# Adding the skip D*x on VectorE and multiplying by the gate on POOL in a pipelined state-space block

## The chip, the cores and the metric

The kernel runs on one core of a Trainium2 chip. The time is device time in microseconds of that core, the median of three runs; smaller is better.

## The reference, cut to what matters

A residual layer-norm block with a selective state-space mixer, followed by a residual layer-norm block with a mixture of eight experts (two chosen per token). The input is 4 sequences of 1024 tokens with 128 features, in float32. Of the mixer, this is what the change concerns:

```
hstate = dA * hstate + dBx
y_t = jnp.einsum('bhdn,bhn->bhd', hstate, C_t)
...
y = y + Dp * xc
y = y * jax.nn.silu(z)
out = jnp.einsum('blhe,hed->blhd', y, W_out)
```

There are 8 heads with 32 inner channels each, so 256 channels, and 16 states per channel. Dp is one number per channel, and xc and z are per channel and token.

## The kernel before, in words

**Tiling and stages.** The tokens are cut into 8 chunks of 512; two chunks make a sequence, and the second takes over the state of the first. The 256 channels of a chunk are two tiles T=0 and T=1 of 128 partitions. Each chunk goes through three stages, each a step apart: stage A (norm, convolution, projections, softplus), stage B (32 scans, i = 0 to 31, each over 128 partitions = 8 channels x 16 states), stage C (output projection, second norm, router, experts), and stage C reaches over two steps. One step thus works on up to four chunks: `ca` in A, `cb` in B, `cc` in the first half of C and `cd` in the second half. The function `steps` writes out the first and last steps and loops over the middle ones.

**Order.** Each engine runs its own list in order. The list is written by hand: in each step a loop over i (or j = 2i, 2i+1 on VectorE) asks, at each place, what the tables PE_AT, ACT_AT, DVE_AT, POOL_AT, SP_AT and the lists ROUTE_AT to ADD_LAST put there. A wait at the head of a list therefore stops everything behind it on that engine.

**A scan step i of chunk cb.** SyncE fetches two rows of 512 values per partition from a DRAM buffer into a ring of 8 (`fetch`, 512 KB as it lands, which waits for the scan 7 before it); ScalarE makes the decay exp in place (L467), three places ahead; VectorE multiplies the drive into one of three PSUM banks (`drives`, L744) and scans (`scan`, L763); POOL multiplies the state by C (`product`, L399); TensorE sums four products at a time into the bank `ps_y` (`y_group`, L592 to L600), four groups for each channel tile.

**The y bank and the gate.** `y_group` starts each of the two channel tiles with a matmul of a diagonal matrix `skip` (built in the set-up, L971) with xc, which puts D*x in the bank (L595), and the products are added to it. When the last of the four groups is there, `gate` on VectorE (L797 to L803) reads the bank, multiplies by silu(z) from `sz` and writes `yg`. For T=0 this is at j=42 of the step in which the chunk is in B; for T=1 it is at j=11 of the next step, where the last group (g=7) is run by TensorE at i=4. TensorE waits for the gate before it begins the next tile's group in the same bank (L594).

**Around the second gate.** TensorE at i=5 has the output projection `out` (L684 to L690, 8 matmuls of 128x128 that the profile shows as 16 records), which waits for both gates; behind it are the second half of the convolution (`in1`), y group 0 of the next chunk (i=6), `in2`, the transposes `turn2` (i=9) and the router (`route`, i=10). VectorE at j=14 has `x2` (L900), which waits for `out`; behind it the statistics of the second norm (L780, L783, L786), and further drives and scans. POOL at i=5 has the inverse deviation `rstd2` (L430), which waits for these statistics; ScalarE normalizes (L477) and copies the transposes (L523); VectorE takes the router's result at j=22 (`top`, L837).

Of the kernel before, what the change touches and what calls it, by code (L numbers as in the profile page):

```python
# [28 lines left out]
ALU = mybir.AluOpType  # L29
# [3 lines left out]
P = 128  # L33
# [33 lines left out]
DVE_AT = dict(stat0=0, stat1=1, stat2=2, dt0=33, dt1=38, gate0=42, gate1=11, x2=14, cstat0=14, cstat1=15,  # L67
              cstat2=15)

POOL_AT = dict(rstd=0, mul0=18, mul1=25, rstd2=5)  # L70

SP_AT = dict(xt=11, store=13, residual=19, spread00=17, spread10=21, spread01=24, spread11=31)

# [45 lines left out]
def build(nc, x, consts, chan, w_in, cw, w_dt, a_log, w_r, b_r, w_1, b_1, w_2, b_2, out):  # L119
# [3 lines left out]
    with ctx:  # L123
        def sb(name, shape, dt=F32):
            return ctx.enter_context(nc.sbuf_tensor(name, shape, dt))
# [24 lines left out]
        wbc = sb("wbc", [P, 2, NT, N, H])  # L150
        wdtr = sb("wdtr", [P, NT, 32])
        wdt = sb("wdt", [64, NT, DT, H])
        skip = sb("skip", [P, NT, P])
        wout = sb("wout", [P, NT, H, DH])
        ones = sb("ones", [1, P])
        minus_half = sb("minus_half", [P, TT])
# [89 lines left out]
        s_pr = sem("product_ready")  # L246
        s_ca = sem("carry_ready")
        s_y = sem("y_groups")
        s_yg = sem("y_gated")

        s_xr = sem("xres_loaded")
# [137 lines left out]
        @block.gpsimd  # L389
        def _(pool):  # L390
            def product(c, i, par):
                n = DI * c + i
                pool.wait_ge(s_h, n + 1)
                if i % NS == 0:

                    nonneg(pool, s_y, NR * c + i // NS - 1)
                if i == 0:
                    pool.wait_ge(s_c, c + 1)
                pool.tensor_tensor(prod[:, n_mod(i), :], state[:, n_mod(i), :], cmat[:, par, :],  # L399
                                   ALU.mult).then_inc(s_pr, 1)  # L400

            def step(ca, cb, cc, cd, par):
                bpar = 1 - par
                for i in range(DI):
                    if cb is not None:
                        product(cb, i, bpar)
                        if bpar == 0 and i % NS == NS - 1:

                            g = i // NS
                            r = n_mod(i - NS + 1)  # L410
                            pool.tensor_copy(carry[:, NS * g:NS * g + NS],
                                             state[:, r:r + NS, TOK - 1]).then_inc(s_ca, 1)
                    if cd is not None:
                        stage_c(cd, DI + i)
                    if cc is not None:
                        stage_c(cc, i)
                    if ca is not None:
                        if i == POOL_AT["rstd"]:
                            pool.wait_ge(s_st, 10 * ca + 10)
                            inverse_std(var, neg_m, rstd, shift, s_rs, ca)  # L420
                        for T in range(NT):
                            if i == POOL_AT[f"mul{T}"]:
                                pool.wait_ge(s_dt, 2 * ca + T + 1)
                                nonneg(pool, s_wr[1][T], 16 * ca)
                                pool.tensor_tensor(val[:, 1, T, :], val[:, 0, T, :], xc[:, par, T, :],  # L425
                                                   ALU.mult).then_inc(s_dx, 1)

            def inverse_std(v, nm, r, sh, done, c):

                pool.tensor_tensor(r[:, :], v[:, :], minus_half[:, :], ALU.pow).then_inc(done, 1)  # L430
                pool.wait_ge(done, 2 * c + 1)
                pool.tensor_tensor(sh[:, :], nm[:, :], r[:, :], ALU.mult).then_inc(done, 1)

            def add_expert(c, e):
                pool.wait_ge(s_sc, E * c + e + 1)
                if e == 0:
                    pool.wait_ge(s_x2, c + 1)
                    nonneg(pool, s_out, 16 * c)
                else:
                    pool.wait_ge(s_ad, 1 + E * c + e)  # L440
                before = acc if e > 0 else x2
                pool.tensor_tensor(acc[:, :, :], scaled[e % 2][:, :, :], before[:, :, :], ALU.add).then_inc(s_ad, 1)  # L442

            def stage_c(c, i):
                if i == POOL_AT["rstd2"]:
                    pool.wait_ge(s_st2, 10 * c + 10)
                    inverse_std(varc, neg_mc, rstdc, shiftc, s_rs2, c)
                for e in range(E):
                    if i == expert_slots(c)[3][e]:
                        add_expert(c, e)  # L450

            pool.wait_ge(s_half, 1)
            steps(pool, step)
# [132 lines left out]
        def _(pe):  # L586
# [3 lines left out]
            def y_group(c, g, par):  # L590

                q = g % NQ  # L592
                if q == 0:
                    nonneg(pe, s_yg, 2 * c + g // NQ)  # L594
                    pe.matmul(ps_y[:, :], skip[:, g // NQ, :], xc[:, par, g // NQ, :], start=True, stop=False)  # L595
                pe.wait_ge(s_pr, DI * c + NS * g + NS)
                for s in range(NS):
                    mm = pe.matmul(ps_y[32 * s:32 * s + 32, :], ysel[:, q, :], prod[:, n_mod(NS * g + s), :],  # L598
                                   start=False, stop=(q == NQ - 1))
                mm.then_inc(s_y, 1)  # L600

            def project(weights, rhs, bank, done=s_ta):
# [133 lines left out]
        def _(dve):  # L736
# [57 lines left out]
                dve.scalar_tensor_tensor(out=val[:, 0, T, :], in0=ps_ab[par][:, :], scalar=0.0, in1=soft[:, :],  # L794
                                         op0=ALU.max, op1=ALU.add).then_inc(s_dt, 1)

            def gate(c, T, par):  # L797

                dve.wait_ge(s_y, NR * c + NQ * (T + 1))
                dve.wait_ge(s_sz, 2 * c + 2)  # L800
                if T == 0:
                    nonneg(dve, s_op, c)
                dve.tensor_tensor(yg[:, T, :], ps_y[:, :], sz[:, par, T, :], ALU.mult).then_inc(s_yg, 1)  # L803

            def split_b2():

# [86 lines left out]
            def stage_c(c, j, par):  # L893

                if j == DVE_AT["gate1"]:
                    gate(c, 1, par)
                if j == DVE_AT["x2"]:
                    dve.wait_ge(s_op, c + 1)
                    dve.wait_ge(s_xr, 16 * (c + 1))
                    dve.tensor_tensor(x2[:, :, :], ps_c[1][:, :].rearrange("p (t d) -> p t d", t=TT),  # L900
                                      xres[:, :, :], ALU.add).then_inc(s_x2, 1)
                if j == DVE_AT["cstat0"]:
                    dve.wait_ge(s_x2, c + 1)
                    stats(x2, st6c, mvc, varc, neg_mc, s_st2, c, 0)
                if j == DVE_AT["cstat1"]:
                    stats(x2, st6c, mvc, varc, neg_mc, s_st2, c, 1)
                if j == DVE_AT["cstat2"]:
                    stats(x2, st6c, mvc, varc, neg_mc, s_st2, c, 2)
                for k in range(R_STEPS):
                    if j == ROUTE_AT[k]:  # L910
                        routing(c, k)

            def step(ca, cb, cc, cd, par):
                bpar = 1 - par
                for j in range(2 * DI):
# [7 lines left out]
                    if cb is not None:  # L923
# [2 lines left out]
                        if j % 2 == 1:  # L926
                            scan(cb, i, bpar)
                        if j == DVE_AT["gate0"]:
                            gate(cb, 0, bpar)
                    if ca is not None and j == 2 * DI - 2:  # L930
                        drives(ca, 0, par)
                    if isinstance(cb, int) and cb == 0 and j == 2 * DI - 3:
# [20 lines left out]
            for T in range(NT):  # L953
                for b in range(2):
# [13 lines left out]
                                         scalar=cst[0:64, K_ONE:K_ONE + 1],  # L968
                                         in1=wdt[:, T, :, :].rearrange("p d h -> p (d h)"),
                                         op0=ALU.mult, op1=ALU.add)  # L970
                dve.tensor_scalar(skip[:, T, :], ident, chn[:, C_DP + T:C_DP + T + 1], None, ALU.mult)  # L971
                last = dve.tensor_tensor(
                    wout[:, T, :, :],
                    chn[:, C_WO + T * DH:C_WO + (T + 1) * DH].unsqueeze(1).to_broadcast([P, H, DH]),
# [70 lines left out]
```

## Time and profile before

| | us |
|---|---|
| median of 3 runs | 700.14 (695.83 to 712.05) |
| the profiled execution | 705.66 |
| its span in the trace | 703.9 |
| VectorE busy | 534.5 (76%) |
| TensorE busy | 560.0 (80%) |
| ScalarE busy | 444.3 (63%) |
| POOL busy | 443.8 (63%) |

The shares are averages over a start with little work, seven full or nearly full steps of about 70 us, and an end of about 50 us in which only the last chunk's experts are left. The difference between the execution's own time and its span, 1.8 us, lies around what the trace shows.

### The profile page before, as it was taken

To read this page: it belongs to the slowest core of one execution; us is meant where nothing else is said; L and a number is where in the kernel's file an instruction comes from. 1 tells how busy PE (TensorE), PEld (TensorE's weight loads), DVE (VectorE), ACT (ScalarE), POOL (GpSimd) and SP (SyncE) were. 2 spreads that over 40 slices of the span, in tenths; PEclk is the share of its full clock that TensorE was granted. 3 is DMA by queue.
4 is the path that set the end of the run, shared out by engine and by line. 5 is a ranking of instruction groups with operands and counts; after the bars stand their busy time and mean duration, and the time that the engine had idled before them with its cause. 6 is when DMAs were issued, how large, how long until landed. Compare 5 with 4: busy or idle time off the path is not lost. (4 is left out here: it accounts for less than half of the span.)

```text
span 703.9 us, 9394 instructions
## 1 busy us (share of the span) xinstructions
PE 560.0 (80%) x2448; PEld 272.9 (39%) x2448; DVE 534.5 (76%) x883; ACT 444.3 (63%) x870; POOL 443.8 (63%) x404
## 2 busy tenths in 40 slices
PE   1654654199999889989968989898998895899697
PEld 0212111043554345435542545243543452355364
DVE  3018778989999997999588989789798979886300
ACT  2434643458787867787557867686768775376254
POOL 0016456556897688768666879477875887578123
PEclk9966857598999899999989999889999998699799
DMA  6059999999999999999999999999999999792000
GB/s 203 0 138 242 235 245 253 253 250 249 275 287 268 217 259 281 264 223 254 258 231 229 224 257 250 238 244 251 251 242 249 257 267 283 217 231 61 15 1 16
DMA packets 56888, 152.50 MB, mean 217 GB/s; under 512 B 5806, under 2 KB 19270, under 8 KB 56838
## 3 DMA queue, kind: packets, MB, share of 16 engines
q1 hardware_dynamic: 56838, 151.96, 88.0%
q8 instruction: 15, 0.25, 0.2%
q14 instruction: 35, 0.29, 0.2%
HBM read 141.46 MB, written 10.49 MB: 216 GB/s over the span
## 5 line engine op out<-in xcount | busy, mean ns | idle before, releaser
L399 POOL TENSOR_TENSOR prod<-state,cmat 128x512 f32<-128x512 f32 x256 | 322.8, 1275 | 130.0 <-DVE state L763 100.0
L467 ACT ACTIVATE rows<-rows,neg_a 128x512 f32<-128x512 f32 x256 | 178.6, 720 | 94.5 <-DMA rows<-spread 87.9
L744 DVE TENSOR_TENSOR ps_dr<-rows,ps_ab 128x512 f32<-128x512 f32 x256 | 173.7, 679 | 29.5 <-DMA rows<-spread 13.0
L763 DVE TENSOR_TENSOR_SCAN state<-rows,carry,ps_dr 128x512 f32<-128x512 f32 x128 | 162.7, 1272 | 9.1 <-ACT rows L467 7.7
L763 DVE TENSOR_TENSOR_SCAN state<-rows,ps_dr 128x512 f32<-128x512 f32 x128 | 155.0, 1211 | 12.6 <-ACT rows L467 11.5
L656 PE MATMUL ps_c<-xn2T,w 128*128 128x512 f32 x224 | 129.4, 662 | 16.6 <-ACT hid L503 16.5
L675 PEld LDWEIGHTS ps_c<-w,hid 128*128 128x128 f32 x896 | 113.4, 194 | 36.1 <-issue 36.1
L675 PE MATMUL ps_c<-w,hid 128*128 128x128 f32 x896 | 124.3, 284 | 0.0
L503 ACT ACTIVATE hid<-ps_c,b 128x512 f32<-128x512 f32 x112 | 77.0, 688 | 50.0 <-PE ps_c L656 49.7
L598 PE MATMUL ps_y<-prod,cst 128*32 128x512 f32 x512 | 79.0, 693 | 7.3 <-POOL prod L399 7.3
L442 POOL TENSOR_TENSOR acc<-scaled,acc 128x512 f32<-128x512 f32 x56 | 71.3, 1273 | 19.1 <-ACT scaled L513 17.2
L513 ACT ACTIVATE scaled<-ps_c,gates 128x128 f32<-128x128 f32 x224 | 63.9, 369 | 14.6 <-PE ps_c L675 14.4
L604 PE MATMUL ps_ab<-xnT,wtap 128*128 128x512 f32 x128 | 65.0, 654 | 4.2 <-ACT xnT L472 2.6
L656 PEld LDWEIGHTS ps_c<-xn2T,w 128*128 128x128 f32 x224 | 36.5, 200 | 52.2 <-ACT hid L503 30.5
L425 POOL TENSOR_TENSOR val<-val,xc 128x512 f32<-128x512 f32 x16 | 20.3, 1271 | 36.0 <-DVE val L794 36.0
L604 PE MATMUL ps_ab<-xc,wbc 128*128 128x512 f32 x64 | 35.8, 687 | 8.8 <-DVE val L794 8.1
L604 PEld LDWEIGHTS ps_ab<-xnT,wtap 128*128 128x128 f32 x128 | 25.5, 210 | 39.4 <-issue 28.3
L794 DVE SCALAR_TENSOR_TENSOR val<-ps_ab,soft 128x512 f32<-128x512 f32 x16 | 10.9, 682 | 37.8 <-ACT soft L497 37.8
L614 PE MATMUL ps_ab<-cst,xn 128*128 128x128 f32 x32 | 6.3, 332 | 39.3 <-ACT xn L477 25.4
L670 PE MATMUL ps_c<-b_split,sel_e 24*128 24x512 bf16 x56 | 22.0, 392 | 16.2 <-ACT scaled L513 16.2
L604 PE MATMUL ps_ab<-xnT,wdt 64*128 64x512 f32 x32 | 24.1, 841 | 12.2 <-ACT xnT L573 7.1
L483 ACT ACTIVATE cv<-ps_ab,chn 128x512 f32<-128x512 f32 x16 | 11.0, 687 | 34.7 <-PE ps_ab L604 34.7
(102 smaller groups left out, 485.2 us busy)
## 6 DMA issues: line engine op xcount, KB each, us to landing
rows<-spread SPq DMA_DIRECT2D x256, 512.0 KB, 10.0
spread<-val SPq DMA_DIRECT2D x32, 256.0 KB, 9.7
xt<-x_in SPq DMA_DIRECT2D x8, 256.0 KB, 6.2
xres<-x_in SPq DMA_DIRECT2D x8, 256.0 KB, 9.3
block_out<-acc SPq DMA_DIRECT2D x8, 256.0 KB, 2.4
w<-w_in SPq DMA_DIRECT2D x1, 1024.0 KB
cw_b<-conv_w_in SPq DMA_DIRECT2D x1, 512.0 KB, 4.0
cst<-consts_in SPq DMA_DIRECT2D x1, 158.0 KB, 2.6
```

Source lines behind the costliest of these rows:

```text
L399: pool.tensor_tensor(prod[:, n_mod(i), :], state[:, n_mod(i), :], cmat[:, par, :], ALU.mult).then_inc(s_pr, 1)
L442: pool.tensor_tensor(acc[:, :, :], scaled[e % 2][:, :, :], before[:, :, :], ALU.add).then_inc(s_ad, 1)
L467: act.activation(rows[:, i % AHEAD, 0, :], rows[:, i % AHEAD, 0, :], ACT.Exp, scale=neg_a[:, d:d + 1]).then_inc(s_de, 1)
L503: act.activation(hid[:, e % 2, half, :], hidden_bank(c, half)[:, :], ACT.Relu, bias=b1[:, 2 * e + half:2 * e + half + 1]).then_inc(s_re1, 1)
L513: op = act.activation(scaled[e % 2][:, t, :], out_bank(c, e)[:, t * P:(t + 1) * P], ACT.Copy, scale=gates[:, t, e:e + 1])
L598: mm = pe.matmul(ps_y[32 * s:32 * s + 32, :], ysel[:, q, :], prod[:, n_mod(NS * g + s), :], start=False, stop=(q == NQ - 1))
L604: mm = pe.matmul(bank[:, :], a, b, start=(j == 0), stop=(j == len(weights) - 1))
L656: pe.matmul(hidden_bank(c, half)[:, :], w1[:, e, half * P:(half + 1) * P], xn2T[:, :], start=True, stop=True).then_inc(s_l1, 1)
L670: pe.matmul(bank[:, :].rearrange("p (t d) -> p t d", t=TT), sel_e[:, e, :], b2_split[:, :].unsqueeze(1).to_broadcast([3 * E, TT, P]), star ...
L675: mm = pe.matmul(bank[:, t * P:(t + 1) * P], hid[:, e % 2, half, t * P:(t + 1) * P], w2[:, e, half, :], start=False, stop=(t == TT - 1 and ...
L744: dve.tensor_tensor(ps_dr[i % DRB][:, :], rows[:, i % AHEAD, 1, :], ps_ab[par][:, :], ALU.mult).then_inc(s_dr, 1)
L763: dve.tensor_tensor_scan(state[:, n_mod(i), :], rows[:, i % AHEAD, 0, :], ps_dr[i % DRB][:, :], initial, ALU.mult, ALU.add).then_inc(s_h, 1)
```

## The change

The matmul with the diagonal goes, and the diagonal with it. VectorE, where it read the bank for the gate, now computes xc * D + y (`add_skip`, a scalar_tensor_tensor whose scalar is a column of `chn`) and writes it to `yg`. POOL then multiplies `yg` by `sz` in place (`gate`). POOL's places are i=21 for T=0, behind the product of that place, and i=5 for T=1, behind the product of i=5 and ahead of `rstd2`. A new semaphore `y_skipped` is raised by VectorE; TensorE waits for it, where it waited for the gate, before it begins a tile's sums in the bank; `out` still waits for `y_gated`, which POOL now raises.

```
-POOL_AT = dict(rstd=0, mul0=18, mul1=25, rstd2=5)
+POOL_AT = dict(gate0=21, gate1=5, rstd=0, mul0=18, mul1=25, rstd2=5)
...
+        s_ys = sem("y_skipped")
...
+                    if cb is not None and i == POOL_AT["gate0"]:
+                        gate(cb, 0, bpar)
                     if cd is not None:
                         stage_c(cd, DI + i)
                     if cc is not None:
+                        if i == POOL_AT["gate1"]:
+                            gate(cc, 1, par)
                         stage_c(cc, i)
...
+            def gate(c, T, par):
+                pool.wait_ge(s_ys, 2 * c + T + 1)
+                pool.wait_ge(s_sz, 2 * c + 2)
+                pool.tensor_tensor(yg[:, T, :], yg[:, T, :], sz[:, par, T, :], ALU.mult).then_inc(s_yg, 1)
...
                 if q == 0:
-                    nonneg(pe, s_yg, 2 * c + g // NQ)
-                    pe.matmul(ps_y[:, :], skip[:, g // NQ, :], xc[:, par, g // NQ, :], start=True, stop=False)
+                    nonneg(pe, s_ys, 2 * c + g // NQ)
                 pe.wait_ge(s_pr, DI * c + NS * g + NS)
                 for s in range(NS):
                     mm = pe.matmul(ps_y[32 * s:32 * s + 32, :], ysel[:, q, :], prod[:, n_mod(NS * g + s), :],
-                                   start=False, stop=(q == NQ - 1))
+                                   start=(q == 0), stop=(q == NQ - 1))
...
-            def gate(c, T, par):
+            def add_skip(c, T, par):
 
                 dve.wait_ge(s_y, NR * c + NQ * (T + 1))
-                dve.wait_ge(s_sz, 2 * c + 2)
                 if T == 0:
                     nonneg(dve, s_op, c)
-                dve.tensor_tensor(yg[:, T, :], ps_y[:, :], sz[:, par, T, :], ALU.mult).then_inc(s_yg, 1)
+                dve.scalar_tensor_tensor(out=yg[:, T, :], in0=xc[:, par, T, :],
+                                         scalar=chn[:, C_DP + T:C_DP + T + 1], in1=ps_y[:, :],
+                                         op0=ALU.mult, op1=ALU.add).then_inc(s_ys, 1)
...
-                dve.tensor_scalar(skip[:, T, :], ident, chn[:, C_DP + T:C_DP + T + 1], None, ALU.mult)
```

## Rows read from the trace of the kernel before

**Rows 1.** The page: busy time; DMA by slice; then one full step's window.
```profile
PE 560.0 (80%) x2448; PEld 272.9 (39%) x2448; DVE 534.5 (76%) x883; ACT 444.3 (63%) x870; POOL 443.8 (63%) x404
...
DMA  6059999999999999999999999999999999792000
...
276.00:346.00 70.00, 63.83 (x302) 32.15 (x304) 65.14 (x103) 53.04 (x105) 53.59 (x47) 0.98 1.01 253
```

**Rows 2.** Groups by line, by form: busy us, mean ns; idle before, releaser.
```profile
L399 POOL TENSOR_TENSOR prod<-state,cmat 128x512 f32<-128x512 f32 x256 | 322.8, 1275 | 130.0 <-DVE state L763 100.0 <-PE ps_y L598 29.7
...
L595 PE MATMUL ps_y<-xc,skip 128*128 128x512 f32 x32 | 16.8, 608 | 0.2 <-DVE yg L803 0.2
...
L425 POOL TENSOR_TENSOR val<-val,xc 128x512 f32<-128x512 f32 x16 | 20.3, 1271 | 36.0 <-DVE val L794 36.0
...
L794 DVE SCALAR_TENSOR_TENSOR val<-ps_ab,soft 128x512 f32<-128x512 f32 x16 | 10.9, 682 | 37.8 <-ACT soft L497 37.8
...
L803 DVE TENSOR_TENSOR yg<-ps_y,sz 128x512 f32<-128x512 f32 x16 | 10.7, 671 | 7.0 <-PE ps_y L598 7.0
```

**Rows 3.** Timeline, VectorE, chunk 2: the gate T=1 and x2 (start, us).
```profile
287.78 0.66 DVE L803 TENSOR_TENSOR yg<-ps_y,sz 128x512 f32<-128x512 f32 x1
...
290.73 0.67 DVE L900 TENSOR_TENSOR x<-ps_c,xres 128x512 f32<-128x512 f32 x1
```

**Rows 4.** Timeline, POOL, same stretch: the products of i=2 to 5.
```profile
284.81 4.97 POOL L399 TENSOR_TENSOR prod<-state,cmat 128x512 f32<-128x512 f32 x4
```

**Rows 5.** Timeline, TensorE, same stretch: the output projection and the convolution behind it.
```profile
288.57 2.05 PE L688 MATMUL ps_c<-wout,yg 128*128 128x128 f32 x16 [0.19 <-DVE yg L803]
290.45 3.60 PE L604 MATMUL ps_ab<-xnT,wtap 128*128 128x512 f32 x8
```

**Rows 6.** Timeline, ScalarE, same stretch: the second normalization.
```profile
295.76 1.65 ACT L477 ACTIVATE xn<-x,shiftc,rstdc 128x128 f32<-128x128 f32 x4 [0.38 <-POOL shiftc L432]
```

**Rows 7.** Timeline, POOL and VectorE: products ahead of x2, x2 of chunks 1, 3, 7.
```profile
214.06 2.50 POOL L399 TENSOR_TENSOR prod<-state,cmat 128x512 f32<-128x512 f32 x2
...
364.95 2.52 POOL L399 TENSOR_TENSOR prod<-state,cmat 128x512 f32<-128x512 f32 x2
...
217.18 0.69 DVE L900 TENSOR_TENSOR x<-ps_c,xres 128x512 f32<-128x512 f32 x1
...
369.06 0.69 DVE L900 TENSOR_TENSOR x<-ps_c,xres 128x512 f32<-128x512 f32 x1 [1.06 <-PE ps_c L688]
...
653.90 0.69 DVE L900 TENSOR_TENSOR x<-ps_c,xres 128x512 f32<-128x512 f32 x1 [2.14 <-PE ps_c L688]
```

**Rows 8.** Timeline, ScalarE and VectorE, chunks 4 and 5: waits ahead of the router's result.
```profile
450.81 0.72 ACT L467 ACTIVATE rows<-rows,neg_a 128x512 f32<-128x512 f32 x1 [1.89 <-DMA rows<-spread]
...
453.50 0.19 DVE L837 TENSOR_REDUCE top<-ps_c 128x4 f32<-128x32 f32 x1 [3.26 <-PE ps_c L703]
...
526.93 0.72 ACT L467 ACTIVATE rows<-rows,neg_a 128x512 f32<-128x512 f32 x1 [0.95 <-DMA rows<-spread]
```

**Rows 9.** Waits of VectorE's scans in total, times, longest; TensorE's timeline at the skip.
```profile
DVE state L763 <- ACT rows L467: 19.1, 10, 3.3
...
407.97 1.02 PE L595 MATMUL ps_y<-xc,skip 128*128 128x512 f32 x2
408.92 1.06 PE L598 MATMUL ps_y<-prod,cst 128*32 128x512 f32 x8
```

**Rows 10.** TensorE's timeline after two gaps, and windows around them (PEclk third from last).
```profile
257.02 1.12 PE L656 MATMUL ps_c<-xn2T,w 128*128 128x512 f32 x2 [2.75 <-ACT hid L503]
483.24 1.12 PE L656 MATMUL ps_c<-xn2T,w 128*128 128x512 f32 x2 [2.86 <-ACT hid L503]
...
256.00:258.00 2.00, 0.98 (x3) 0.51 (x4) 2.00 (x3) 2.00 (x6) 1.52 (x3) 1.00 1.10 251
...
486.00:488.00 2.00, 2.00 (x10) 0.14 (x2) 2.00 (x3) 0.19 (x1) 0.40 (x1) 0.50 1.04 281
```

More of the change, by code:

```diff
@@ L152, in build @@
         wdt = sb("wdt", [64, NT, DT, H])
-        skip = sb("skip", [P, NT, P])
         wout = sb("wout", [P, NT, H, DH])
@@ L895, in stage_c @@
                 if j == DVE_AT["gate1"]:
-                    gate(c, 1, par)
+                    add_skip(c, 1, par)
                 if j == DVE_AT["x2"]:
@@ L928, in step @@
                         if j == DVE_AT["gate0"]:
-                            gate(cb, 0, bpar)
+                            add_skip(cb, 0, bpar)
                     if ca is not None and j == 2 * DI - 2:
```

## The prediction

> **What bounds the kernel now.** I read the page's busy times first, then a window over one full step, then the timelines of the engines around the two gates, then the waits. Over the span no engine is full, but in the step from 276 to 346 us VectorE is busy for 65.14 of 70 us, TensorE for 63.83, POOL for 53.59, and the DMA share is 1.01 [rows 1]. So in a full step VectorE has about 5 us of idle time, TensorE 6, and the transfers are always under way. VectorE's list is the spine: each fetch waits for a scan of seven places before it, each product of POOL for a scan. What delays VectorE in the middle of a step delays the next fetches, unless VectorE would have waited there anyway. The change is therefore to be priced at the places where VectorE waits.
>
> **TensorE's part.** 16 matmuls with the diagonal go, 16.8 us busy in the trace [rows 2]. On the queue each takes the distance to the next matmul's start, 408.92 - 407.97 = 0.95 us [rows 9], so 15.2 us of TensorE's time, two per chunk. The one for T=1 of the chunk before (g=4, i=22) lies in the packed run of expert matmuls late in a step. There ScalarE waits for TensorE's hidden sums, the decays behind them in its list come late, and a scan waits: VectorE's scans lose 19.1 us in 10 waits, up to 3.3 us, to ScalarE's decays [rows 9]. I count five of these ten as standing behind this run, one in each of the steps that hold experts and scans with a long wait, and give each back 0.95 us: -4.75 us. The other matmul (g=0, i=6) lies between `out` and the transposes for the router. The transposes wait for ScalarE's normalization, and that for POOL (0.38 us [rows 6]), so TensorE is there before its data and only waits longer: nothing. What each removed matmul may be worth is bounded by 0 and 0.95 us.
>
> **VectorE's part.** 16 gates of 0.671 us become 16 scalar_tensor_tensor [rows 2]. The nearest row is the softplus one, also with one operand in PSUM and one in SBUF: 0.682 us [rows 2]. That is +0.2 us in sum, on VectorE's path. The trace does not show this form with a column as scalar at this size. Below, I see no gain, as the same number of elements is read and written; above, two passes instead of one would be +0.67 us each, 10.7 us in sum, and I take the row and not this. VectorE no longer waits for `sz`, which was ready anyway.
>
> **POOL's part.** 16 multiplications, both inputs in SBUF: the row of the same shape is L425 with 1.271 us, the products have 1.275 [rows 2]. That is 20.3 us more for POOL, which stands at 53.59 of 70 in a full step [rows 1] and spends 130.0 us of the span waiting before products, 100.0 of it for scans [rows 2]. A multiplication at i=21 (T=0) goes into these waits: the products behind it start up to 1.3 us later and catch up, and nobody waits for this half of `yg` before the next step. Zero; if POOL had no such idle time, up to 1.27 us for each of eight chunks, 10 us. It also stands ahead of mul1 (i=25), for which SyncE's spread at i=31 waits, six places later.
>
> The Trainium skill's GPSIMD Engine Reference, section Engine selection, speaks against this part: it gives elementwise work on a tile to VectorE and calls GpSimd about twice slower for two inputs, and its table has the ratio 1.96. By that an estimate is 0.671 x 1.96 = 1.32 us, where the trace has 1.271 [rows 2]; over the eight second gates the sum would differ by 0.4 us.
>
> **The second gate, which is the dear one.** For T=1 the path was: VectorE's gate, TensorE's `out`, VectorE's x2, with two other operations of VectorE between. In chunk 2 it fits without a gap: the gate starts at 287.78, `out` at 288.57, x2 at 290.73 with no wait [rows 3, 5]. Now POOL's multiplication comes between, and it stands behind the product of i=5 in POOL's list. POOL works off the products of i=2 to 5 from 284.81 to 289.78 [rows 4], later than the gate ends on VectorE. So the multiplication runs from 289.78 to 291.05; `out` takes 2.05 us [rows 5] and ends at 293.1; x2 starts 2.4 us later than 290.73. VectorE stands still in that time, with the statistics, further drives and scans behind x2. TensorE stands in front of `out`, with the convolution's second half [rows 5], the next y group and the transposes behind it; POOL's `rstd2` stands behind its gate but waits for VectorE's statistics anyway. All move together, so the chain from x2 to the router's result moves by the same amount.
>
> The same sum for the others. Chunk 1: products end at 216.56, the gate at 217.83, `out` at 219.9, x2 was at 217.18: 2.7 [rows 7]. Chunk 3: 367.47, 368.74, 370.8, and x2 had itself waited, to 369.06: 1.75 [rows 7]. The pattern of products alternates with the chunk, so I take 2.4 for chunks 2, 4 and 6 and 2.7 for 1 and 5. In the first chunk's step no experts hold up POOL, and in chunk 7, where x2 waited 2.14 us for `out` [rows 7], nothing else is running: 1.27 each. Sum: 7.2 + 5.4 + 1.75 + 2.5 = 16.9 us.
>
> Part of it was waited for anyway. In chunk 4 VectorE waited 3.26 us for the router's result, and ahead of it ScalarE had stood 1.89 us at a decay until its rows landed [rows 8]. Those rows were asked for before x2, so they land as before, and a chain that comes 2.4 us later loses only 0.5. In chunk 5 the same wait is 0.95 [rows 8]. That takes off 2.85 us and leaves 14.05.
>
> **Sum.** 14.05 + 0.2 - 4.75 = 9.5 us, on the profiled execution 705.66 + 9.5 = 715.2 (1.8 us of the 705.66 lie outside its span). That execution was 5.5 us above the median of 700.14, within the spread shown (695.83 to 712.05), so for the median I give 700.14 + 9.5, rounded 709.
>
> **Rivals.**
>
> *The transfers hide it.* The DMA share is 1.01 in a full step [rows 1]. If the transfers set the pace, a stop of VectorE in the middle only lets the ring refill, as in chunk 4, and a step does not get longer. For it: the waits of rows 8, and nines in nearly all slices of the DMA row [rows 1]. Against it: the ring holds eight rows, SyncE asks for the next only after a scan, and in chunk 2 VectorE has no idle time at x2. Then the 14.05 us shrink to about 1.3 for the last chunk, where no transfers are left, and the saving stands: 1.3 + 0.2 - 4.75 = -3, so 697. This is the rival that ends on the other side, not slower. It decides if the step's end is set by landings in the new trace.
>
> *TensorE is the bound.* With 63.83 of 70 us [rows 1] it is close. If all of the 15.2 us counted and the second gate hid, 685. Against it: it stands before its data at both ends of the removed matmul of i=6.
>
> *The clock falls at the new gap.* TensorE would idle some 2.4 us ahead of `out` in each middle step. In the trace one gap of 2.75 us was followed by a granted clock of 1.00 and one of 2.86 us by 0.50, that is 1.2 in place of 2.4 GHz, in the window of 486 to 488 us [rows 10]. So it may go either way. If it falls, the 3.60 us of the convolution [rows 5] become up to 7.2, ScalarE's copy of it stands ahead of the normalization in its list, and of the 3.6 us all but the 0.38 us that ScalarE waits for POOL [rows 6] come on the path: about 3.2 in each of six steps, if every gap does it 19 us, so 728; with half of them 719.
>
> The Trainium skill's TensorE: Matmul & The Clock Gate, section HAM oscillation, describes this: a wait that recurs in every turn of a loop can put the array back to the slow clock in every turn. By that rule the time would be the 728 of this rival; the trace agrees at the one gap and not at the other.
>
> **How the numbers follow.** The forecast, a second gate that is only partly hidden: 0.58, at 709, its own range 703 to 715. The transfers hide it: 0.19, at 697. TensorE is the bound: 0.04, at 685. The clock falls at some or all gaps: 0.15, at 719 to 728. The rest, 0.04, for a dearer operation of VectorE or POOL (up to 10 us more). The range that holds 8 in 10 reaches from 696 to 720. A measurement of this kernel tells about 2% from no change, that is below 686 or above 714. Slower by over 2%: all of the clock's case, most of the rest and a little over a tenth of the forecast, 0.25. Faster by over 2%: 0.04. Within: 0.71.
>
> **What would show it.** Right: x2 with a wait of about 2 us for `out` in most chunks, `out` waiting for `yg` of POOL, the products ahead of POOL's gate ending after VectorE's add; the add near 0.68 us, POOL's gate near 1.27; TensorE busy some 15 us less, and the waits of scans for decays a little less than 19.1 us. Wrong: x2 without a wait, or with it but the router's result no later against the step's start; a span that does not grow although x2 waits; or a granted clock that falls right after the gate in most steps. If the add takes over 1 us, VectorE's term was mis-sized.

## The result, and the profile after

In the first comparison the changed kernel takes 716.39 us (713.08 to 724.5, four executions) where the kernel before takes 704.94 (695.83 to 712.05, four): a ratio of 1.0215 with an interval of 1.0151 to 1.0278. That is 15 us longer (1.0215 - 1 = 0.0215 of 704.94 is 15.2; the interval's ends give 10.6 and 19.6). In a second comparison it takes 719.72 where the kernel before takes 706.24: 1.025 (1.017 to 1.0329), which is 17.7 us (12.0 to 23.2). The ratios leave disturbed executions out, so that they are not the plain quotients of the medians, which differ by 11.45 and 13.48 us. The forecast was 9.5 us longer and within 2%; what came is slower by about 2%, with the bound of 2% inside both intervals. The forecast's 709 stood on the median of three, 700.14; with a fourth execution that median is 704.94, so 4.8 of the 7.4 us between 709 and 716.39 lie in where it started from. The 9.5 us are the figure to hold against 15.2 and 17.7.

The profiled execution of the changed kernel took 713.08 us with a span of 711.3; it is the shortest of its four. Its page, the line of busy times:

```profile
PE 554.0 (78%) x2416; PEld 272.1 (38%) x2416; DVE 534.7 (75%) x881; ACT 443.7 (62%) x870; POOL 462.9 (65%) x420
```

Against [rows 1], TensorE has 32 records and 6.0 us less, and POOL 16 instructions and 19.1 us more. The diagonal took 16.8 us [rows 2], and VectorE's sum is unchanged, so TensorE has lost less than what was taken away: something else on it has become longer. The groups by line and form (busy us, mean ns; idle before, releaser) show what:

```profile
L612 PE MATMUL ps_ab<-xnT,wtap 128*128 128x512 f32 x128 | 67.4, 674 | 4.2 <-ACT xnT L481 2.6 <-ACT cv L492 1.6
...
L435 POOL TENSOR_TENSOR yg<-yg,sz 128x512 f32<-128x512 f32 x16 | 20.4, 1272 | 0.9 <-DVE yg L810 0.9
...
L696 PE MATMUL ps_c<-wout,yg 128*128 128x128 f32 x128 | 20.7, 328 | 17.8 <-POOL yg L435 17.8
...
L810 DVE SCALAR_TENSOR_TENSOR yg<-xc,chn,ps_y 128x512 f32<-128x512 f32 x16 | 11.7, 728 | 7.5 <-PE ps_y L606 7.5
```

POOL's multiplication takes 1.272 us, as forecast. VectorE's add takes 0.728, not 0.682. The output projection is the same 128 records as before, but has 20.7 us of busy time; in the kernel before the eight of 1.95 to 2.05 us, of which [rows 5] have one, make 16.0. From the kernel before, the group and two waits (engine and line, what it waited for: us in total, times, longest):

```profile
L688 PE MATMUL ps_c<-wout,yg 128*128 128x128 f32 x128 | 16.0, 278 | 3.0 <-DVE yg L803 3.0
...
DVE top L837 <- PE ps_c L703: 21.3, 8, 7.4
...
DVE x L900 <- PE ps_c L688: 4.8, 4, 2.1
```

The waits of the changed kernel, in the same form:

```profile
DVE x L909 <- PE ps_c L696: 24.5, 8, 3.7
...
DVE top L846 <- PE ps_c L711: 18.8, 8, 7.4
PE ps_c L696 <- POOL yg L435: 17.8, 7, 4.5
...
DVE state L771 <- ACT rows L476: 12.7, 9, 3.1
...
DVE ps_dr L752 <- DMA rows<-spread: 9.7, 16, 1.8
```

x2 waited for `out` for 4.8 us in the kernel before, and waits for 24.5 now: 19.7 more, where the prediction had 16.9. The wait for the router's result (`top`) was 21.3 and is 18.8; scans waited for decays 19.1 us [rows 9] and now 12.7; drives waited for their rows 13.0 and now 9.7.

The timeline of chunk 2 is the passage that the prediction worked out from [rows 3 to 5] (start, us; in brackets the idle time ahead and its releaser):

```profile
285.49 4.95 POOL L399 TENSOR_TENSOR prod<-state,cmat 128x512 f32<-128x512 f32 x4
...
288.46 0.71 DVE L810 SCALAR_TENSOR_TENSOR yg<-xc,chn,ps_y 128x512 f32<-128x512 f32 x1
...
290.41 1.26 POOL L435 TENSOR_TENSOR yg<-yg,sz 128x512 f32<-128x512 f32 x1
...
291.80 2.75 PE L696 MATMUL ps_c<-wout,yg 128*128 128x128 f32 x16 [2.74 <-POOL yg L435]
...
294.34 4.61 PE L612 MATMUL ps_ab<-xnT,wtap 128*128 128x512 f32 x8
...
294.58 0.69 DVE L909 TENSOR_TENSOR x<-ps_c,xres 128x512 f32<-128x512 f32 x1 [3.03 <-PE ps_c L696]
...
305.83 0.19 DVE L846 TENSOR_REDUCE top<-ps_c 128x4 f32<-128x32 f32 x1 [1.70 <-PE ps_c L711]
```

VectorE's add ends at 289.17, but POOL is with its products until 290.44 (285.49 + 4.95); its multiplication runs to 291.67, and only then does `out` begin. `out` takes 2.75 us and not 2.05, the convolution's second half behind it 4.61 and not 3.60 [rows 5]. Windows of two microseconds, four there and one each of chunks 4 and 5, say why (busy time of TensorE, its weight loads, VectorE, ScalarE and POOL; then the granted clock, which is the share of TensorE's full clock that the profile shows as allowed, DMA share and GB/s):

```profile
290.00:292.00 2.00, 0.20 (x1) 0.21 (x2) 1.55 (x2) 1.11 (x2) 1.66 (x2) 1.00 1.06 274
292.00:294.00 2.00, 2.00 (x15) 2.00 (x15) 0.00 (x0) 0.72 (x1) 0.00 (x0) 0.74 1.05 262
294.00:296.00 2.00, 2.00 (x5) 1.01 (x5) 1.38 (x5) 0.00 (x0) 0.00 (x0) 0.50 1.04 262
296.00:298.00 2.00, 2.00 (x6) 0.97 (x5) 1.75 (x7) 0.00 (x0) 0.00 (x0) 0.91 0.81 219
...
448.00:450.00 2.00, 2.00 (x9) 1.77 (x9) 0.33 (x1) 0.72 (x1) 0.00 (x0) 0.51 1.05 242
...
522.00:524.00 2.00, 1.93 (x17) 1.93 (x18) 0.00 (x0) 0.72 (x1) 0.02 (x1) 1.00 1.05 252
```

TensorE stands for 2.74 us, and while `out` runs the granted clock falls from 1.00 to 0.50, from 2.4 to 1.2 GHz. The last two windows are those of `out` in chunk 4, where it is 0.51, and in chunk 5, where it stays at 1.00; in chunks 1 and 6 it falls to 0.50 as well, and in chunk 3 it doesn't. The same passage of all eight chunks, from the timelines of the two kernels:

| chunk | x2 waited, before | after | more | forecast | gap ahead of `out`, after | `out`, after |
|---|---|---|---|---|---|---|
| 0 | 1.41 | 1.71 | 0.30 | 1.27 | none | 2.05 |
| 1 | 0 | 3.41 | 3.41 | 2.7 | 2.66 | 2.53 |
| 2 | 0 | 3.03 | 3.03 | 2.4 | 2.74 | 2.75 |
| 3 | 1.06 | 2.92 | 1.86 | 1.75 | 0.62 | 2.05 |
| 4 | 0 | 3.75 | 3.75 | 2.4 | 2.75 | 3.46 |
| 5 | 0.23 | 2.78 | 2.55 | 2.7 | 2.33 | 2.05 |
| 6 | 0 | 3.47 | 3.47 | 2.4 | 4.53 | 3.78 |
| 7 | 2.14 | 3.48 | 1.34 | 1.27 | 2.21 | 2.05 |

In chunks 3, 5 and 7, where `out` kept its 2.05 us, the wait grew by 5.75 us in sum and the forecast was 5.72. In chunks 1, 2, 4 and 6 it grew by 13.66 and the forecast was 9.9; in those four `out` is 4.3 us longer than 2.05 each would make it. So the shortfall of this sum lies where the clock fell; chunk 0, with 0.30 for a forecast 1.27, goes the other way.

### The profile page after: what moved, and what is told of

Same layout as the page of the kernel before. It is cut to its first block and busy times, and to the rows that moved or that the text cites. A ratio compares the mean times of both kernels' runs of the same rounds, so it can differ in the third digit from the quotient of the medians.

```text
span 711.3 us, 9360 instructions
## 1 busy us (share of the span) xinstructions
PE 554.0 (78%) x2416; PEld 272.1 (38%) x2416; DVE 534.7 (75%) x881; ACT 443.7 (62%) x870; POOL 462.9 (65%) x420
## 5 line engine op out<-in xcount | busy, mean ns | idle before, releaser
L664 PE MATMUL ps_c<-xn2T,w 128*128 128x512 f32 x224 | 131.2, 670 | 13.4 <-ACT hid L512 13.1
L522 ACT ACTIVATE scaled<-ps_c,gates 128x128 f32<-128x128 f32 x224 | 63.8, 369 | 12.7 <-PE ps_c L683 12.4
L612 PE MATMUL ps_ab<-xnT,wtap 128*128 128x512 f32 x128 | 67.4, 674 | 4.2 <-ACT xnT L481 2.6
L439 POOL TENSOR_TENSOR rstdc<-varc,minus_half 128x4 f32<-128x4 f32 x8 | 8.1, 1017 | 49.7 <-DVE neg_mc L795 49.7
L678 PE MATMUL ps_c<-b_split,sel_e 24*128 24x512 bf16 x56 | 21.7, 388 | 16.6 <-ACT scaled L522 15.1
```

What stands on the lines that cost most here:

```text
L522: op = act.activation(scaled[e % 2][:, t, :], out_bank(c, e)[:, t * P:(t + 1) * P], ACT.Copy, scale=gates[:, t, e:e + 1])
L612: mm = pe.matmul(bank[:, :], a, b, start=(j == 0), stop=(j == len(weights) - 1))
L664: pe.matmul(hidden_bank(c, half)[:, :], w1[:, e, half * P:(half + 1) * P], xn2T[:, :], start=True, stop=True).then_inc(s_l1, 1)
L678: pe.matmul(bank[:, :].rearrange("p (t d) -> p t d", t=TT), sel_e[:, e, :], b2_split[:, :].unsqueeze(1).to_broadcast([3 * E, TT, P]), star ...
```

## The experiments

All ratios are to the kernel before, run beside each kernel on the same chip. Where a diff has no other note it is against the changed kernel.

**The second gate back on VectorE.** The add stays, and VectorE multiplies T=1 itself, right behind the add; POOL keeps T=0.

```
-                        if i == POOL_AT["gate1"]:
-                            gate(cc, 1, par)
...
+                if T == 1:
+                    dve.wait_ge(s_ys, 2 * c + 2)
+                    dve.wait_ge(s_sz, 2 * c + 2)
+                    dve.tensor_tensor(yg[:, 1, :], yg[:, 1, :], sz[:, par, 1, :], ALU.mult).then_inc(s_yg, 1)
```

> The changed kernel with the multiplication of T=1 taken off POOL: VectorE adds the skip and multiplies right behind it, POOL keeps the multiplication of T=0, and no matmul with the diagonal comes back. Theory: the price of the change is x2 waiting for POOL at the second gate (24.5 us of waits in the changed kernel, 4.8 before), and the relief of the scans' waits for decays (19.1 to 12.7 us) comes from the matmul that TensorE no longer runs late in the step. Then x2's waits fall back to about 5 us, the scans' waits stay at 12 to 14, VectorE pays 8 x 0.68 = 5.4 us and 16 x 0.06 = 1.0 for the longer add, and the time is the kernel before's within 1% (ratio 0.99 to 1.00). Rival: the relief came from VectorE's stop at x2, in which the ring of rows refills. Then the scans' waits go back to about 19 us, and the ratio is 1.01. If POOL's wait is not the price, the ratio stays at 1.02.

Measured: 1.0145 (1.0078 to 1.0212), a miss. The wait of x2 is back near the kernel before's, as expected (6.0 us), and the scans wait 16.7 us for decays, between what the theory and its rival had; so the time had to be elsewhere. VectorE's new multiplication is 1152 ns in the mean, and the timeline (POOL, VectorE and TensorE, chunks 2, 4 and 7) shows a pattern:

```profile
283.02 4.95 POOL L399 TENSOR_TENSOR prod<-state,cmat 128x512 f32<-128x512 f32 x4
...
286.74 1.78 DVE L814 TENSOR_TENSOR yg<-yg,sz 128x512 f32<-128x512 f32 x1
...
288.65 3.05 PE L694 MATMUL ps_c<-wout,yg 128*128 128x128 f32 x16 [2.06 <-DVE yg L814]
...
435.43 4.95 POOL L399 TENSOR_TENSOR prod<-state,cmat 128x512 f32<-128x512 f32 x4
...
439.15 1.78 DVE L814 TENSOR_TENSOR yg<-yg,sz 128x512 f32<-128x512 f32 x1
...
651.59 2.70 POOL L449 TENSOR_TENSOR acc<-scaled,acc 128x512 f32<-128x512 f32 x2
...
655.11 0.69 DVE L814 TENSOR_TENSOR yg<-yg,sz 128x512 f32<-128x512 f32 x1
```

In chunks 2 and 4 the multiplication ends 0.55 us after POOL's run of products ends (283.02 + 4.95 = 287.97 and 286.74 + 1.78 = 288.52; 440.38 and 440.93). In chunk 7 POOL's latest instruction, an addition of the experts' sums, has ended at 654.29, before the multiplication starts, and the same instruction takes 0.69. The Trainium skill's page SBUF — State Buffer, section Who interferes with whom, says that VectorE's second SBUF input comes through a read interface which it shares with GpSimd, and calls that sharing an "exclusive lock". The trace agrees: in all seven chunks in which POOL is running a product when VectorE's multiplication starts, the multiplication ends 0.55 us after that product. It goes the other way too: in chunks 1, 3, 5 and 6 POOL's next product takes 1.72 us in place of 1.27. In chunk 2 the delay opens a gap of 2.06 us ahead of `out`, and `out` takes 3.05 us: this kernel is no free gate, and it can't say what POOL's detour costs.

**Only T=0 changed.** The T=1 half is as before (diagonal, gate on VectorE); T=0 has the add on VectorE and the multiplication on POOL, and the diagonal at i=6 is gone.

```
-                pool.wait_ge(s_ys, 2 * c + T + 1)
+                pool.wait_ge(s_ys, c + 1)
...
+                    if g // NQ == 1:
+                        pe.matmul(ps_y[:, :], skip[:, :], xc[:, par, 1, :], start=True, stop=False)
...
+                if T == 1:
+                    dve.wait_ge(s_sz, 2 * c + 2)
+                    dve.tensor_tensor(yg[:, 1, :], ps_y[:, :], sz[:, par, 1, :], ALU.mult).then_inc(s_yg, 1)
+                    return
...
```

> Only T=0 as in the change; T=1 as in the kernel before, with its diagonal matmul at i=22 and its gate on VectorE. Theory: the POOL multiplication at i=21 hides in POOL's waits, and the T=0 matmul at i=6 stood where TensorE waits anyway, so nothing happens: ratio 0.995 to 1.005, x2's waits about 5 us, the scans' waits for decays about 19 us. Rival: the multiplication at i=21 holds up the products behind it; then the ratio is 1.005 to 1.015 with longer waits of TensorE for products.

Measured: 1.0031 (0.9982 to 1.0081). x2 waits 4.5 us, as in the kernel before. So the T=0 half neither costs nor saves anything that this measures; it could be 5.7 us at most by the interval's end, and the greater part of the 15 us stands at T=1. Two waits of this trace serve further down: with x2 as before, the scans wait 25.1 us for decays, and VectorE 19.1 us for the router's result.

**POOL's second gate ahead of the product of i=5.** Nothing else changes than its place in POOL's list.

```
                 for i in range(DI):
+                    if cc is not None and i == POOL_AT["gate1"]:
+                        gate(cc, 1, par)
...
-                        if i == POOL_AT["gate1"]:
-                            gate(cc, 1, par)
```

> The changed kernel with POOL's second multiplication put ahead of the product of i=5 instead of behind it. Theory: part of the wait at x2 is POOL's queue, one product of 1.27 us; the output projection starts about 1.2 us earlier in the six middle chunks, x2's waits fall from 24.5 us to about 16, and the time falls by 4 to 8 us against the changed kernel (ratio about 1.01). Rival: POOL's queue is not what holds it (the add itself or a slow clock of TensorE is): waits of x2 stay above 22 us and the ratio at 1.02.

Measured: 1.0111 (1.0051 to 1.0171), about half of the price, though this interval and the two of the changed kernel overlap a little. The waits:

```profile
DVE x L909 <- PE ps_c L696: 14.8, 8, 3.5
...
PE ps_c L696 <- POOL yg L435: 11.3, 6, 4.0
```

x2 waits 10 us less than in the changed kernel. The gaps ahead of `out` are 0.86 to 1.59 us in chunks 1, 2, 4 and 5, and there it takes 2.05; only in chunk 6, behind a gap of 3.98, does it take 3.78. So in these waits POOL's queue ahead of the gate is paid twice, as time and through the clock.

**The late matmul kept.** The matmul with the diagonal for T=1 (g=4, i=22) runs again and is then overwritten by the first product sum, so it takes its time and adds nothing.

```
...
+                    if g in (4,):
+                        pe.matmul(ps_y[:, :], skip[:, g // NQ, :], xc[:, par, g // NQ, :], start=True, stop=True)
...
```

> The changed kernel with the diagonal's matmul for T=1 still run at i=22 (its sum is overwritten by the y group behind it, so it is load and nothing else). Theory: the relief of the scans' waits comes from this matmul's absence, 0.95 us in five steps or more; then the scans' waits for decays go from 12.7 back to 17 or more, and the time rises by about 5 us over the changed kernel (ratio about 1.03). Rival: the relief comes from the ring refilling while VectorE stands at x2; then the scans' waits stay at 12 to 14 and the time stays (ratio 1.02).

Measured: 1.03 (1.024 to 1.036). Against 1.0215 and 1.025 this is 0.5 to 0.85%, 3.5 to 6.0 us, with the forecast's 4.75 in the middle. But the intervals overlap, so that nothing at all is not excluded either. The expectation had the scans' waits for decays rise from 12.7 to 17 or more, and they are 21.3 us; that tells nothing, because the changed kernel's second trace, further down, has 20.8 without this matmul.

**A filler ahead of `out`.** TensorE gets two matmuls of 128x512 on data that are there anyway, written to the bank that `out` then overwrites, ahead of its wait for the gate. The gate comes no earlier.

```
+                    nonneg(pe, s_sc, E * c)
+                    if isinstance(c, int):
+                        pe.wait_ge(s_w2, 16 * FFN)
+                    for _ in range(2):
+                        pe.matmul(ps_c[1][:, :], win2[:, 2, :],
+                                  w1[:, 0:2, :].rearrange("p e h -> p (e h)"), start=True, stop=True)
                     pe.wait_ge(s_yg, 2 * c + 2)
-                    nonneg(pe, s_sc, E * c)
```

> The changed kernel with two matmuls of 128x512 on constants put ahead of the output projection, into the bank that it then overwrites; TensorE would otherwise idle there for POOL's gate. They take 1.9 us of the 2.7 us of idle time. Theory: the output projection's longer records (20.7 us busy against 16.0 before) and the longer convolution behind it come from a clock that falls in that idle time; with the filler the projection's busy time goes back to 16 to 17 us, x2's waits fall from 24.5 us by 3 to 5, and the time falls by 2 to 5 us against the changed kernel (ratio 1.014 to 1.018). Rival: the clock is not part of the price; then x2's waits stay or grow by the filler's overhang in chunks where TensorE was late, and the ratio is 1.02 or more.

Measured: 1.014 (1.0064 to 1.0216). The waits, and the timeline of the same passage of chunk 2:

```profile
DVE x L914 <- PE ps_c L701: 20.8, 8, 3.7
...
PE ps_c L701 <- POOL yg L435: 5.4, 5, 2.3
```

```profile
288.94 0.71 DVE L815 SCALAR_TENSOR_TENSOR yg<-xc,chn,ps_y 128x512 f32<-128x512 f32 x1
...
290.91 1.27 POOL L435 TENSOR_TENSOR yg<-yg,sz 128x512 f32<-128x512 f32 x1
...
292.23 2.05 PE L701 MATMUL ps_c<-wout,yg 128*128 128x128 f32 x16 [0.96 <-POOL yg L435]
...
294.32 0.69 DVE L914 TENSOR_TENSOR x<-ps_c,xres 128x512 f32<-128x512 f32 x1 [2.28 <-PE ps_c L701]
```

POOL's multiplication starts 1.97 us after VectorE's add does, as in the changed kernel (1.95), but TensorE's idle time ahead of `out` is 0.96 us, `out` has its 2.05 again, and x2 waits 2.28 us, 0.75 less. Of all eight chunks only chunk 6 still has a long `out` (3.31, behind a gap of 2.32). The group of `out` is back at 17.6 us from 20.7, the convolution at 63.0 from 67.4. The wait of x2 is 16.0 us more than in the kernel before (20.8 - 4.8), where the forecast at full clock had 16.9; 1.26 of the 16.0 are chunk 6's. In time this is 0.75 to 1.1% against the two runs of the changed kernel, 5 to 8 us; the intervals overlap, so the traces carry this and the times only agree.

**The sum written back to the bank.** As the first experiment, but for T=1 VectorE's add writes its sum into the bank, and the multiplication reads it there, so that only one of its inputs is in SBUF; TensorE's next sums wait for that multiplication. Against the first experiment's kernel:

```
-                    nonneg(pe, s_ys, 2 * c + g // NQ)
+                    if g == 0:
+                        nonneg(pe, s_yg, 2 * c)
+                    else:
+                        pe.wait_ge(s_ys, 2 * c + 1)
...
+                total_y = ps_y[:, :] if T == 1 else yg[:, 0, :]
-                dve.scalar_tensor_tensor(out=yg[:, T, :], in0=xc[:, par, T, :],
+                dve.scalar_tensor_tensor(out=total_y, in0=xc[:, par, T, :],
...
-                    dve.tensor_tensor(yg[:, 1, :], yg[:, 1, :], sz[:, par, 1, :], ALU.mult).then_inc(s_yg, 1)
+                    dve.tensor_tensor(yg[:, 1, :], ps_y[:, :], sz[:, par, 1, :], ALU.mult).then_inc(s_yg, 1)
```

> As the experiment with the second gate on VectorE, but the sum of y and skip is written back into its PSUM bank and multiplied from there, so that VectorE's second operation reads one operand from PSUM and one from SBUF, as the gate of the kernel before. In that experiment this operation, with both operands in SBUF, took 1.15 us in the mean (0.69 to 1.78). Theory: it was slowed by POOL running at the same time; with one operand in PSUM it takes 0.67 to 0.70 us each time, VectorE saves some 3.8 us, and the ratio falls from 1.0145 to about 1.005 to 1.01. Rival: the slowness is that of an operation right behind the one whose result it reads; then it stays above 1 us and the ratio at 1.0145.

Measured: 0.9961 (0.9914 to 1.0009), clear of the changed kernel's intervals and better than the 1.005 to 1.01 expected. The groups:

```profile
L812 DVE SCALAR_TENSOR_TENSOR ps_y<-xc,chn,ps_y 128x512 f32<-128x512 f32 x8 | 5.8, 728 | 7.6 <-PE ps_y L607 7.6
...
L818 DVE TENSOR_TENSOR yg<-ps_y,sz 128x512 f32<-128x512 f32 x8 | 5.5, 691 | 0.3
```

The multiplication is at 691 ns although POOL runs beside it, and it still reads what the instruction ahead of it has just written: so the first experiment's 1152 ns were not that dependence. x2 waits 5.5 us. VectorE has one operation more at the second gate than the kernel before, some 6 us over the eight chunks, and the time is still not longer. It is the best version of this study, level with the kernel before and 18 to 20 us below the changed kernel (1.0215 and 1.025 less 0.9961, of 705). From the first experiment's kernel to this one it is 1.8%, some 13 us (5 to 21 by the intervals' ends, on two chips), of which the shorter multiplication explains 3.7 (9.2 to 5.5 us) and POOL's four longer products there, 0.45 us each, at most 1.8; where the rest lies stays open.

**POOL's gate in halves.** The third experiment's kernel with the add and the multiplication for T=1 in two halves of 256 tokens, and `out` beginning on the first. Against that kernel:

```
+                for k in range(T + 1):
+                    a, b = k * TOK // (T + 1), (k + 1) * TOK // (T + 1)
+                    pool.wait_ge(s_ys, 3 * c + T + k + 1)
+                    pool.tensor_tensor(yg[:, T, a:b], yg[:, T, a:b], sz[:, par, T, a:b], ALU.mult).then_inc(s_yg, 1)
...
+                        if t == TT // 2:
+                            pe.wait_ge(s_yg, 3 * c + 3)
...
```

> As the experiment with POOL's gate ahead of the product, and the second add and its gate cut in halves of 256 tokens, so that the output projection begins when the first half is gated. Theory: what is left of the wait at x2 (14.8 us in that experiment, 4.8 in the kernel before) is the chain add, gate, projection; with halves it is 0.6 to 0.9 us shorter per chunk, x2's waits are 8 to 10 us, and the ratio falls from 1.011 to about 1.003 (0.998 to 1.007). Rival: the fixed part of each operation eats it, two halves of POOL take more than 1.5 us together; then the ratio stays at 1.01.

Measured: 1.0006 (0.9948 to 1.0063), x2 waits 10.2 us in sum. So the work may lie on POOL at no measurable loss, if POOL comes to it at once and TensorE starts on half of it. A half takes POOL 725 ns of the whole's 1269, and VectorE 461 of 738. The second half begins a little before the first ends, so by busy time over the eight chunks the halves are paid with 0.14 us per chunk on POOL (11.3 us for 10.2) and 0.11 on VectorE (6.8 for 5.9).

**A y group moved ahead of `out`.** The seventh kernel with the next chunk's first y group in TensorE's gap instead of behind the projection.

```
+                        if i == PE_AT["out"]:
+                            y_group(cb, 0, bpar)
-                        if i >= Y_AT and (i - Y_AT) % NS == 0:
+                        if i > Y_AT and (i - Y_AT) % NS == 0:
```

> As the halves, and the first y group of the next chunk (i=6) moved ahead of the output projection in TensorE's list, where it fills the wait for the gate. Theory: about 1 us of TensorE's work behind the projection moves into its idle time; x2's waits stay or fall slightly, the transposes waited for ScalarE anyway, so the ratio is that of the halves within 0.003, with a higher clock if the idle time was what made it fall. Rival: the group waits for products that POOL has not made yet, or for the add, and pushes the projection back; then x2's waits grow by up to 1 us per chunk and the ratio by 0.005 to 0.01.

Measured: 1.0107 (1.0037 to 1.0176), the rival of the expectation. TensorE's wait for POOL falls from 7.6 to 1.5 us, and x2's rises from 10.2 to 14.1: the gap is filled with work that itself waits for products and pushes the projection back. Less idle time of TensorE, and a longer kernel, by intervals that overlap a little.

**The changed kernel again**, because the scans' wait for decays in its first trace, 12.7 us, could be a gain or chance.

> The changed kernel itself, unaltered, to size its price. By the waits of its first trace the sum is: x2's waits +19.7 us, the longer add +1.0, the router's waits -2.5, the scans' waits for decays -6.4, the drives' waits for rows -3.3, so +8.5 us, ratio 1.012. By the first comparison of times it is 1.0215, about 15 us. Theory: the relief in the first trace (12.7 us of scans' waits for decays) was that of one lucky execution, and the price lies at 1.018 to 1.024, with scans' waits nearer to 16 us in a second trace. Rival: the trace's sum is right and the ratio comes to 1.010 to 1.014.

Measured: 1.025 (1.017 to 1.0329), just above the theory's 1.018 to 1.024. Its waits:

```profile
DVE x L909 <- PE ps_c L696: 25.8, 8, 4.2
DVE state L771 <- ACT rows L476: 20.8, 10, 5.0
PE ps_c L696 <- POOL yg L435: 20.0, 8, 4.5
```

What the change makes at the second gate is there again (25.8 for x2, and `out` at 3.38 to 3.78 us in chunks 2, 4, 5 and 6); the low wait for decays is not. One trace can't size that wait: two executions of one kernel differ by 8 us in it. In this trace the gap of 2.67 us in chunk 1 left `out` at 2.05, and one of 2.07 in chunk 5 was followed by 3.38: the length of the gap alone does not decide it.

**The sixth kernel with its multiplication in halves**, `out` beginning on the first.

```
+                    for k in range(2):
+                        a, b = k * TOK // 2, (k + 1) * TOK // 2
+                        dve.tensor_tensor(yg[:, 1, a:b], ps_y[:, a:b], sz[:, par, 1, a:b], ALU.mult).then_inc(s_yg, 1)
...
```

> As the experiment with the sum in the bank, and VectorE's multiplication of T=1 cut in halves of 256 tokens, so that the output projection begins after the first. Theory: the second operation is then only half in front of the projection; the fixed part of one more operation is about 0.1 us on VectorE, the projection starts 0.3 us earlier, and the ratio is that experiment's 0.996 within 0.004, with TensorE's waits for the gate a little below 6.6 us. Rival: the halves cost VectorE more than they give, 0.4 us each or more in the fixed part; then the ratio is 1.00 to 1.005.

Measured: 1.0047 (1.0001 to 1.0092), where the rival stood. In the profiled execution, at 712.08 us one of the longest of its twelve, x2 waits 3.6 us, 1.9 less than in the sixth kernel, but the two halves take 419 ns each, 6.0 us in all for 5.5, and nothing is gained.

## Why the prediction was low: the term that failed, and what held

**Where it holds.** T=0 on POOL, with the matmul at i=6 gone, costs and gives nothing that the second experiment measures. The price stands at the second gate, and half of it is POOL's queue: the add ends on VectorE, and POOL comes to its multiplication only behind its products (1.24 us later in chunk 2, 290.41 - 289.17). In chunks 3, 5 and 7, whose `out` kept the full clock, x2's waits grew as forecast (5.75 us for 5.72); in chunk 0 by 0.30 for 1.27.

**The step that failed** is the size of the term "Sum: 7.2 + 5.4 + 1.75 + 2.5 = 16.9 us". It took `out` at 2.05 us everywhere, the full clock. Measured are 19.7 and 21.0 us (24.5 and 25.8 less 4.8), 2.8 and 4.1 more, and the table above puts the difference where the clock fell. At 1.2 GHz in place of 2.4 `out` lasted up to 3.78 us. With the filler, and so with the clock held in all chunks but one, the term measured 16.0. The prediction had this fall as a rival, "the clock falls at the new gap", at 0.15, and treated it as a kernel of its own beside the forecast. It is rather a further term in the forecast's own sum: the falls at `out` follow the very gap that the delay makes. In four of eight steps, in both traces, it fell. The rival's "with half of them 719" is near the measured time, but it priced each fall by the convolution alone (3.2 us); what the rows show for chunks 1, 2, 4 and 6 is 0.48, 0.70, 1.41 and 1.73 us on `out`, ahead of x2, and 1.24, 1.01 and 0.27 on the convolution in the first three of them.

**The smaller term.** The add with a column as scalar is 0.728 us and not the 0.682 of the row that I took, so the 16 cost 0.9 us (16 x 0.057) instead of 0.2.

**The give-backs, not shown.** The prediction took two terms off. Of the 2.85 us for a router's result that was waited for anyway, the traces seem to show 2.5 and 3.0 (21.3 us in the kernel before, 18.8 and 18.3 now). But this wait is also 19.1 us in the second experiment, where x2 waits as in the kernel before, and 16.6 in the sixth; in chunk 4, the main one of the term, the 3.26 us of [rows 8] are 1.17 in the second experiment as in the changed kernel. So the fall is not shown to be due to a chain that comes later. The 4.75 us for the late matmul were to come from the scans' waits for decays. They were 19.1 us, are 12.7 and 20.8 in the two traces of the changed kernel, and reach 25.1 in the second experiment; one trace can't show a term of this size, and the fourth experiment's times agree with it without setting it apart from nothing.

**The sum again.** What the traces measure of the price is 19.7 + 0.9 = 20.6 us, by the second trace 21.0 + 0.9 = 21.9. Less the forecast's 4.75 these are 15.9 and 17.2, where the comparisons have 15.2 (10.6 to 19.6) and 17.7 (12.0 to 23.2). Up to 2.5 us come on top for the convolution's slower half (1.24 + 1.01 + 0.27), as far as it isn't hidden. So the sum closes, but only with a give-back that is argued. The first trace's own span grew by only 7.4 us (711.3 - 703.9): its execution is the shortest of four, and its scans waited 6.4 us less for decays than in the kernel before. The second trace, with a span of 717.7, does not have that.

**The rivals.** That the transfers hide the stop is refuted: with most of the stop removed (sixth experiment, x2 waits 5.5 us) 18 to 20 us go. The drives do wait 3.3 us less for their rows in the first trace of the changed kernel, but less still, 6.6 us in all, in the first experiment, where x2 hardly waits; so this isn't shown to come from the stop. That TensorE is the bound is refuted by the result itself: it has 6.0 us less busy time, and the kernel takes longer. The clock at `out` fell in half of the steps, and the rival's 728, for a fall at every gap, was too high. The Trainium skill's TensorE: Matmul & The Clock Gate, section HAM oscillation, describes a loop that has the slow clock in every turn; the two traces agree in four steps of eight each.

**What stays open.** What decides, at like gaps, whether the clock falls; what the removed late matmul gives back; and most of the 9 us between the first and the sixth experiment beyond the multiplication's own time.

## What to carry to other kernels

Before moving an operation to an engine with idle time, look at what that engine is doing at the moment at which the result is due: here POOL is idle for over a third of the span, and yet 1.24 us late in chunk 2. Where a move opens a gap in front of a matmul on the path, take the matmul at both clock levels into the same sum, not into a case of its own. A wait that changes by 8 us between two executions of one kernel can't be given back in a sum from one trace. And before giving VectorE an operation with both inputs in SBUF, see what POOL runs beside it; an operand that stays in PSUM avoids the meeting.

## What the runs showed of the hardware

VectorE's multiplication of two SBUF tiles (128x512, float32) takes 0.69 us with POOL idle and up to 1.78 beside POOL's products, and ends 0.55 us after the product that was running when it started; with one operand in PSUM 0.691, beside them or not. A scalar_tensor_tensor with a column as scalar takes 0.728 to 0.738 us. One instruction over half of the tokens takes more than half of the time of one over all: 725 of 1269 ns on POOL, 461 of 738 and 419 of 691 on VectorE. In the two traces of the changed kernel, eight gaps of 2.07 to 4.54 us ahead of `out` were followed by an `out` of 2.53 to 3.78 us, and seven of 0.62 to 2.67 us by one of 2.05.
